# Two graph networks on one core: the second network's first-layer rows read in 32-token blocks and turned by VectorE's block transpose

### What is the reference?

```python
# x: (128, 64, 384) float32, adj: (128, 64, 64), W*: (2, 384, 384)
x = _layernorm(x + _L0_gnn_ref(x, adj, ...))     # first (gated) network, two layers
x = _layernorm(x + _L1_gnn_ref(x, adj, ...))     # second (softmax) network, two layers

def layer(h, ...):                               # one layer of the second network
    u = einsum('bid,bjd->bij', h, h) / sqrt(D)
    a = softmax(u, axis=-1)
    delta = a * adjacency_matrix
    attn = delta / (sum(delta, axis=-1) + 1e-10)
    hl, hs, hr = h @ wl.T + b_l, h @ ws.T + b_s, h @ wr.T + b_r
    ctx = (attn * upper) @ hl + diagonal(attn) * hs + (attn * lower) @ hr
    return relu((ctx - mean) / sqrt(var + 1e-12) * g + beta)
```

### What was edited?

The rows of layer 0 of the second network are no longer read as 128 tokens by 384 features. They are read so that partition `32q + t` holds token `t` of each of sixteen 32-token blocks, features `96q` to `96q + 95`, in four DMAs. One VectorE transpose of 32x32 blocks, 128x512 in all, then fills a `turn` bank, with the feature `96q + 32k + p` on partition `32q + p`. The rows of the first-layer weights are loaded in the same order. VectorE issues three such transposes for each unit of layer 0; TensorE's twelve are gone there. Those of layer 1 stay. The residual `x_res` is read from HBM in the plain order and no longer copied from `x_in`.

```diff
+def flip(dve, sh, s, k, bank):
+    blocks = sh.x_blocks[s][:, :, k * QUAD:(k + 1) * QUAD]
+    return dve.transpose(sh.turn[bank][:].rearrange("p (b t) -> p b t", b=TOK // QUAD), blocks)
...
+    x1_b = x1.rearrange("(i s b t) (q f) -> i s q t b f", s=STREAMS, b=TOK // QUAD, t=QUAD, q=QUADS)
...
             def next_weights(n):
-                sp.dma_start(next_stage[n % 2][:], next_w[n][0].rearrange("(k p) o -> p k o", p=P))\
-                    .then_inc(next_stage_in[n], 16)
+                rows = next_w[n][0].rearrange("(q k p) o -> q p k o", q=QUADS, k=KO)
+                for q in range(QUADS):
+                    sp.dma_start(next_stage[n % 2][quarter(q)], rows[q]).then_inc(next_stage_in[n], 16)
...
                 for unit in range(UNITS):            # the first network's tensor program
-                    if not more:
-                        next_turn(0)
-                        next_turn(1)
...
                     else:
-                        next_turn(2)
                         next_scores()
...
                 if turn_next:                        # the first network's vector program
                     turn_lo(i, unit + 1, 2)
+                if not more:
+                    next_flip(0)
+                    next_flip(1)
                 mask_scores(i, unit)
                 if not more:
                     next_turn_lo(0)
+                    next_flip(2)
...
             def load_x(i, s):
-                sp.dma_start(x_in[s][:], x_v[i, s]).then_inc(x_loaded[s], 16)
+                for q in range(QUADS):
+                    sp.dma_start(sh.x_blocks[s][quarter(q)], x_b[i, s, q]).then_inc(x_loaded[s], 16)
...
-                    sp.wait_ge(x_loaded[s], 16 * (i + 1))
-
                     wait(sp, summed, i * (STREAMS * NT) + (s + 1 - STREAMS) * NT)
-                    sp.dma_start(x_res[s][:], x_in[s][:]).then_inc(x_copied[s], 16)
+                    sp.dma_start(x_res[s][:], x_v[i, s]).then_inc(x_copied[s], 16)
...
+                    turn_next = layer_of(unit + 1) == 1
...
-                    if more:
+                    if turn_next:
                         turn_block(i, unit + 1, 0)
                         turn_block(i, unit + 1, 1)
                     values(i, unit, 9)
-                    if more:
+                    if turn_next:
                         turn_block(i, unit + 1, 2)
...
+            def flip_block(i, unit, k):
+                s = unit % STREAMS
+                dve.wait_ge(x_loaded[s], 16 * QUADS * (i + unit // UNITS + 1))
+                if k < 2:
+                    dve.wait_ge(prob_lo_ready, nth(i, unit - 1, 2, 1))
+                else:
+                    dve.wait_ge(ht_ready, nth(i, unit, KO, k - 2))
+                flip(nc.vector, sh, s, k, (unit * KO + k) % 2).then_inc(turned, 1)
...
                 probabilities_lo(i, unit)            # up_to_contexts
+                if flip_next:
+                    flip_block(i, unit + 1, 0)
+                    flip_block(i, unit + 1, 1)
                 biased_value(i, unit, 7)
                 biased_value(i, unit, 8)
                 if more:
                     turn_lo(i, unit + 1, 0)
+                    if flip_next:
+                        flip_block(i, unit + 1, 2)
                     turn_lo(i, unit + 1, 1)
```

More of the change, by code:

```diff
@@ L20 @@
 RING = 4
+QUAD = 32
+QUADS = P // QUAD
 BIG = 1e30
@@ L72, in __init__ @@
         self.z = [sb(f"z{s}", [P, NT, self.HC]) for s in range(STREAMS)]
+        self.x_blocks = [b[:].rearrange("p t h -> p (t h)").rearrange("p (b f) -> p b f", b=TOK // QUAD)
+                         for b in self.x_in]
         self.bias = sb("bias", [P, 3, layers, H])
@@ L96, in three_products, with quarter @@
     return ((H_hi, W_hi), (H_hi, W_lo), (H_lo, W_hi))
+def quarter(q):
+    return slice(q * QUAD, (q + 1) * QUAD)
+def flip(dve, sh, s, k, bank):
+    blocks = sh.x_blocks[s][:, :, k * QUAD:(k + 1) * QUAD]
+    return dve.transpose(sh.turn[bank][:].rearrange("p (b t) -> p b t", b=TOK // QUAD), blocks)
 def symmetric_scores(pe, sh, s):
@@ L280, in one_pass @@
                         sp.wait_ge(stored[s], 16 * 2)
-                        sp.dma_start(x_in[s][:], x1_v[0, s]).then_inc(sh.x_loaded[s], 16)
+                        for q in range(QUADS):
+                            sp.dma_start(sh.x_blocks[s][quarter(q)], x1_b[0, s, q]).then_inc(sh.x_loaded[s], 16)
                 for s in range(STREAMS):
@@ L391, in contexts @@
                     mm.then_inc(work_full, 1)
[L393 to L402, removed]
             def next_scores():
@@ L451, in next_weight_hi @@
             def next_weight_hi(n):
-                act.wait_ge(next_stage_in[n], 16)
+                act.wait_ge(next_stage_in[n], 16 * QUADS)
                 act.wait_ge(work_full, used(PASSES - 1, value_use(STREAMS - 1, NT - 1)))
@@ L704, in turn_lo, with next_flip @@
                                         ALU.subtract).then_inc(ht_ready, 1)
+            def next_flip(k):
+                dve.wait_ge(sh.x_loaded[0], 16 * QUADS)
+                if k < 2:
+                    dve.wait_ge(turn_read, nth(PASSES - 1, UNITS - 1, KO, KO - 1))
+                else:
+                    dve.wait_ge(sh.ht_ready, k - 1)
+                flip(nc.vector, sh, 0, k, k % 2).then_inc(sh.turned, 1)
             def next_turn_lo(k):
@@ L933, in softmax_layers @@
     x_v = x1.rearrange("(i s t p) h -> i s p t h", s=STREAMS, t=NT, p=P)
+    x_b = x1.rearrange("(i s b t) (q f) -> i s q t b f", s=STREAMS, b=TOK // QUAD, t=QUAD, q=QUADS)
     out_v = out.rearrange("a n h -> (a n) h").rearrange("(i s t p) h -> i s p t h", s=STREAMS, t=NT, p=P)
@@ L1047, in one_pass @@
                 for s in range(STREAMS):
-                    sp.wait_ge(x_loaded[s], 16 * (i + 1))
                     wait(sp, summed, i * (STREAMS * NT) + (s + 1 - STREAMS) * NT)
-                    sp.dma_start(x_res[s][:], x_in[s][:]).then_inc(x_copied[s], 16)
+                    sp.dma_start(x_res[s][:], x_v[i, s]).then_inc(x_copied[s], 16)
                     if not last:
                         sp.wait_ge(turned, nth(i, s, KO, KO - 1))
-                        sp.wait_ge(x_copied[s], 16 * (i + 1))
                         load_x(i + 1, s)
@@ L1082, in turn_block @@
             def turn_block(i, unit, k):
[L1084 to L1089, removed]
+                s = unit % STREAMS
+                pe.wait_ge(z_ready, i * (STREAMS * NT) + NT * (s + 1))
                 if k < 2:
@@ L1095, in turn_block @@
                 for t in range(NT):
-                    mm = pe.transpose(bank[:, t * P:(t + 1) * P], src[:, t, k * P:(k + 1) * P], eye)
+                    mm = pe.transpose(bank[:, t * P:(t + 1) * P], z[s][:, t, k * P:(k + 1) * P], eye)
                 mm.then_inc(turned, 1)
@@ L1530, in up_to_contexts @@
                 more = not (last and unit == UNITS - 1)
+                flip_next = more and layer_of(unit + 1) == 0
                 for j in range(3, 6):
@@ L1597, in _ @@
             biased_value(0, 0, 6)
+            flip_block(0, 1, 0)
+            flip_block(0, 1, 1)
             biased_value(0, 0, 7)
@@ L1601, in _ @@
             turn_lo(0, 1, 0)
+            flip_block(0, 1, 2)
             turn_lo(0, 1, 1)
```

### What did one profiled run look like?

How to read it: one execution, slowest core, us unless ns; L and a number is a source line. 1 busy time by engine, 2 the same in 40 slices (tenths; PEclk the granted TensorE clock), 3 DMA queues, 4 the chain that set the end, 5 groups by cost and what they waited for, 6 DMA issues and landing times.

```text
span 1762.3 us, 30629 instructions
## 1 busy us (share of the span) xinstructions
PE 1692.4 (96%) x9856; PEld 1599.4 (91%) x9856; DVE 1261.4 (72%) x2736; ACT 883.7 (50%) x1785; POOL 826.2 (47%) x848
## 2 busy tenths in 40 slices
PE   7999999999999999999789999999999999999994
PEld 6989889888888989988789999999999999999994
DVE  4587685857768586776866867768677686776766
ACT  4545455464544646455444464454544545544542
POOL 5143242424324243332555646666465664656635
PEclk9999999999999999999999999999999999999997
DMA  7014021020301202030120020200202012020200
GB/s 224 1 31 152 6 85 34 24 89 7 113 6 35 84 24 89 6 113 17 63 93 1 21 92 21 92 0 23 90 21 92 0 48 65 21 92 0 75 2 36
DMA packets 76357, 91.98 MB, mean 52 GB/s; under 512 B 29600, under 2 KB 67488, under 8 KB 76320
## 3 DMA queue, kind: packets, MB, share of 16 engines
q1 hardware_dynamic: 76320, 91.51, 15.8%
HBM read 53.75 MB, written 25.17 MB: 45 GB/s over the span
## 4 chain that ended last, share of the span: by engine, by line
PE 38%; issue 37%; POOL 16%; DVE 4%; ACT 2%; SPq 1%; POOLq 0%; DMA 0%; ACTq 0%; DVEq 0%
PE b_work L1135 24%; PE b_work L1147 5%; POOL b_ht L599 3%; POOL g_qv_lo L617 3%; POOL s_v_lo L1317 3%; PE b_work L355 2%; PE b_turn L1096 2%; PE b_score_ps L105 2%; POOL b_z L1341 1%; PE b_score_ps L369 1%; PE b_work L379 1%; POOL g_keep_l L612 1%; POOL g_sigma L626 1%; POOL g_a_nat L613 1%; POOL b_z L1343 1%
## 5 line engine op out<-in xcount | busy, mean ns | idle before, releaser
L1135 PE MATMUL b_work<-b_w_hi,b_ht 128*128 128x384 f32 x2304 | 613.3, 339 | 2.2 <-DVE s_own L1579 2.0
L1135 PEld LDWEIGHTS b_work<-b_w_hi,b_ht 128*128 128x128 f32 x2304 | 418.8, 188 | 2.6 <-DVE s_own L1579 2.1
L1135 PE MATMUL b_work<-b_w_lo,b_ht 128*128 128x384 f32 x1152 | 385.7, 335 | 0.0
L355 PE MATMUL b_work<-b_ht,b_w_hi 128*128 128x512 f32 x1152 | 357.7, 392 | 10.1 <-DVE b_w_lo L692 10.1
L1317 POOL TENSOR_TENSOR s_v_lo<-s_v_full,s_v_hi 128x384 fp32r<-128x384 f32 x256 | 248.0, 985 | 197.8 <-ACT s_v_hi L1230 197.3
L617 POOL TENSOR_TENSOR g_qv_lo<-g_v_full,g_qv_hi 128x384 fp32r<-128x384 f32 x128 | 133.1, 1059 | 369.1 <-ACT g_qv_hi L492 369.1
L355 PEld LDWEIGHTS b_work<-b_ht,b_w_hi 128*128 128x128 f32 x1152 | 216.1, 189 | 51.9 <-issue 10.1
L355 PE MATMUL b_work<-b_ht,b_w_lo 128*128 128x512 f32 x576 | 225.7, 392 | 0.0
L1135 PEld LDWEIGHTS b_work<-b_w_lo,b_ht 128*128 128x128 f32 x1152 | 217.1, 188 | 0.0
L715 DVE TENSOR_TENSOR g_qv_lo<-b_work,g_qv_hi 128x512 fp32r<-128x512 f32 x192 | 128.8, 687 | 118.1 <-ACT g_qv_hi L480 116.2
L379 PE MATMUL b_work<-b_w_hi,b_ht 128*128 128x384 f32 x768 | 206.4, 336 | 0.0
(11 more groups left out here) (139 smaller groups left out, 3228.8 us busy)
## 6 DMA issues: line engine op xcount, KB each, us to landing
b_x_in<-in_x_t SPq DMA_DIRECT2D x16, 768.0 KB, 7.1
g_x_res<-in_x SPq DMA_DIRECT2D x16, 768.0 KB, 7.7
x<-b_z SPq DMA_DIRECT2D x16, 768.0 KB, 4.0
b_x_in<-x SPq DMA_DIRECT2D x16, 768.0 KB, 5.1
s_x_res<-b_x_in SPq DMA_DIRECT2D x16, 768.0 KB, 6.2
out<-b_z SPq DMA_DIRECT2D x15, 768.0 KB, 3.6
b_a_tr<-in_adj_t SPq DMA_DIRECT2D x64, 64.0 KB, 3.3
g_a_nat<-in_adj SPq DMA_DIRECT2D x32, 64.0 KB, 2.4
```

Source lines behind the costliest of these rows:

```text
L355: mm = pe.matmul(bank[:], w, h, start=(n == 0), stop=(n == len(pairs) - 1))
L1135: mm = pe.matmul(bank[:, 0:H], h, w, start=(n == 0), stop=(n == len(pairs) - 1))
```

### How fast was the old version?

| | us |
|---|---|
| time, median of 3 (lowest to highest) | 1763.65 (1763.06 to 1764.72) |
| the profiled execution's own time | 1764.14 |
| its span | 1762.3 |
| TensorE matmul busy | 1692.4 (96%) |
| VectorE busy | 1261.4 (72%) |
| ScalarE busy | 883.7 (50%) |
| GpSimd busy | 826.2 (47%) |
| mean granted TensorE clock | 0.991 |

### What happened to the run time?

Change in run time: +0.56%.

| | before | after |
|---|---|---|
| time, median (lowest to highest), us | 1763.65 (1763.06 to 1764.72) | 1773.52 (1772.96 to 1774.55) |
| profiled execution's own time / its span, us | 1764.14 / 1762.3 | 1773.70 / 1771.9 |
| TensorE / VectorE busy, us | 1692.4 / 1261.4 | 1679.4 / 1287.6 |
| mean granted TensorE clock | 0.991 | 0.989 |

The ratio is 1.0056, 95% interval 1.0045 to 1.0067: 9.9 us slower. TensorE lost 13 us of work and VectorE gained 26, and the program became longer. Two lines of the page after show the smaller TensorE share and the chain of work that ended last, of which VectorE now holds 13%, where it was 4%.

What follows compares the result with a forecast made beforehand. It took a chain over VectorE, ScalarE and GpSimd, not TensorE, to set the passes, so their savings become waits. 1763.65 + 1 (change of networks) + 0 gave near 1764.5 us, range 1755 to 1773.

Steps and rivals of the forecast that it cites:

- the three outcomes: Whole kernel: chances 0.30 faster by over 0.2%, 0.40 within, 0.30 slower.
- TensorE's saving in the fourth unit of each pass would be lost: Fourth unit: TensorE comes 1.3 us earlier, VectorE leaves its stretch when it did before; the saving turns into waits.
- A flip was put at 0.65 us: VectorE: one flip estimated from the pitch of other 128x512 operations, 1.29/2 = 0.65 us; three make 1.95 us.
- the 1.3 us saved in this next unit becomes more waiting too: Unit after the fourth: TensorE's last context waits for GpSimd's last four subtractions, so the 1.3 us saved becomes waiting.
- within about 0.3 us: Fourth unit: three flips fill VectorE's 2.25 us of gaps, so it leaves when before, within about 0.3 us.
- fourth and first unit together win nothing: Both savings of a pass, 2.6 us, turn into waits at the ring and for GpSimd; seven passes win about nothing.
- The change of networks: Between the two networks: VectorE has a backlog, so three flips there cost about 1 us.
- The first flips inside the second network: First flip of the second network: TensorE's 5.7 us wait only moves to the scores, adding 0.
- a flip would take 1.2 us: Slower side: a 1.2 us flip adds 1.6 us per pass, 11 us, giving 1775 us; no chance of its own.
- VectorE would pack better in the fourth unit: Faster side: 1.3 us kept in seven fourth units, 9 us, giving 1755 us; no chance of its own.
- A lower clock: Slower side: longer TensorE waits may lower the granted clock; no size or chance of its own.

### Why the prediction missed: VectorE was late into the contexts of the first unit

The forecast was 1764.5 us, range 1755 to 1773, with the three outcomes nearly even; 1773.52 us lies just outside, and the way was slower by 0.56%. A flip is one block transpose on VectorE; three of them, for stream 0 of the next pass, stand in the fourth unit of a pass and three, for stream 1, in the first unit of the next. The fold is the pair of matmuls with which TensorE begins each unit.

**What held.** The forecast said that TensorE's saving in the fourth unit of each pass would be lost, because GpSimd's last low halves of the next unit's values come when a chain over VectorE, ScalarE and GpSimd lets them, and TensorE does not set it. From the fold of the fourth unit to the end of those subtractions it takes 53.32 us before and 53.44 us after. With the flips of stream 0 alone the fourth unit took 26.06 us for 26.90 and the next 28.54 for 27.71: the sum stayed at 54.6 us, and that kernel took 1765.05 us against 1763.55. In the change the fourth unit wins 0.82 us, and TensorE then waits 0.51 us at the ring of PSUM banks and 1.10 us for GpSimd (0.78 before). A flip was put at 0.65 us; from the start of two of them to the next operation it is 1.23 us (1298.60 to 1299.83), 0.62 us each, so the price was right. The Trainium skill's "Vector Engine (DVE) Microarchitecture Reference", section 3.8 "The reshape front-end and per-opcode configuration", says that the transposing front end is pipelined to sustain one element per cycle per lane. The trace agrees: a flip takes 726 ns (median), and the other operations of 128x512 among VectorE's costliest groups take 675 to 749 ns on average.

**The step that failed** is "the 1.3 us saved in this next unit becomes more waiting too ... and seven passes win about nothing". It followed TensorE and GpSimd through the first unit of a pass and put nothing for what three flips do to VectorE there. VectorE had been following the context products closely: before, it read the first context 0.42 us ahead of the fold that ends the unit. The flips add about 1.9 us and the gaps take only part of it. In the fourth unit VectorE had idled 2.25 us between the low halves of the probabilities and the tenth value, and this stretch grew only from 7.56 to 7.77 us; in the first unit it had idled 1.70 us, and the same stretch grew from 7.02 to 7.78. After the change it read the first context 0.55 us behind the fold. That read frees the PSUM bank that the first value product of the second unit needs: the product started 0.63 us after the fold before and 1.22 us after it with the flips, 0.05 us behind the end of the read. So TensorE, which had already waited for GpSimd, waited again, and the second unit, in which no flip stands, went from 26.87 to 27.78 us. This is the main cause: VectorE, made late by the flips of the first unit, holds up the second, 7 x 0.91 = 6.4 of the 9.9 us. With the flips of stream 1 alone the kernel took 1770.27 us, 6.7 over the kernel before, and the second unit 27.78. With the flips kept and some 1.2 us of statistics cut from VectorE in the first unit the kernel took 1766.82 us, 2.65 above the kernel before on the same chip where the change is 9.9 above it, and the second unit 26.89; the same cut in the kernel before was worth nothing (1764.07 against 1764.17).

**Smaller terms.** In the fourth unit VectorE was forecast to be done with the tenth value when it was before, "within about 0.3 us"; counted from the fold it is 0.2 us later. That fourth and first unit together win nothing was right too, but they take 0.13 us more, 0.9 us in seven passes. The change of networks was put at 1 us. The first fold after it came 1.4 us later in the change, 1.9 us with the flips of stream 0 alone, but 0.5 us with the cut statistics, where the program up to there is that of the change, and 0.5 us also without any flip. So the runs allow from nothing to some 2 us, and leave it open whether this term was right. The first flips inside the second network were forecast to cost nothing, and their unit is 0.15 us longer (36.59 for 36.44); without any flip it took 36.50.

**Rivals named.** That a flip would take 1.2 us and so cost 11 us, 1775 us in all, comes near the measured time for the wrong reason: it took 0.62. That VectorE would pack better in the fourth unit and save 9 us did not happen: that unit became 0.82 us shorter, and the next gave it back. VectorE kept a gap of 0.61 us there, because the high half of the first turned bank comes from ScalarE, which had first waited 2.51 us for a value that VectorE, busy with the flips, added late. A lower clock was no cause in the passes: in the two stretches from 1300 to 1340 and from 1340 to 1370 us, a first and a second unit, the granted clock is 1.00 with the flips. The new memory traffic was no cause either. The trace has 107,989 packets for 76,357, and the Trainium skill's "DMA: Bandwidth & Descriptors", table Specifications, puts the smallest transfer for line rate at 512 bytes, so pieces of 384 are below it. Yet with all of the change but the flips, in even smaller pieces of 128 bytes, the kernel took 1763.65 us against 1763.55. The trace agrees with a load that is hidden: in the change the last rows for a pass are issued by 1577.2 us, land in at most 9.6 us, and are first flipped at 1628.16 us.

### What carries over to other kernels?

Before work is moved to an engine with 72% busy time, follow that engine through each unit in which it would stand, up to the operation that frees a buffer for the next unit, and compare that instant with the moment the freed buffer is wanted; here the bank had been free for 0.43 us when it was wanted, against 1.9 us of new work. A wait of TensorE for one engine need not absorb the lateness of another: the unit that ends at a wait for GpSimd hid TensorE's gain, and let VectorE's delay pass into the next unit. Milestones that recur once per unit, such as the starts of the two folding matmuls here, tell in which unit the time changes, often one where the diff has no line.

### What did the runs show of the hardware?

The block transpose of 128x512 float32 from SBUF, in runs of 32 elements, into PSUM takes 726 ns (median of 48), hardly more than an operation on two tensors of the same shape (689 ns on average for the subtractions that make `ht_lo`). In bare engine time it is a poor exchange: a set of three takes VectorE 1.9 us, where TensorE's twelve took 1.3, both counted from start to start.

Behind waits of up to 1.2 us no set of twelve score matmuls in the kernels with flips took more than 1.70 us. Behind waits of 2.5 to 3.2 us TensorE's clock had sometimes fallen and sometimes not, so the length of the one wait does not tell. In the kernel with every flip doubled TensorE waited 2.53 us before its twelve score matmuls again and again. In one pass the scores then took 1.70 us at a granted clock of 1.00, in another 2.93 us at 0.50, and in others 2.39 and 2.61 us. After 3.14 us they took 2.49 us once and 2.93 us once, and 2.93 us is also what they took in the change after 5.09 us:

```profile
1321.82 1.70 PE L123 MATMUL b_score_ps<-b_ht 128*128 128x256 f32 x12 [2.53 <-DVE b_ht L1415]
...
1465.01 2.93 PE L123 MATMUL b_score_ps<-b_ht 128*128 128x256 f32 x12 [3.14 <-DVE b_ht L1415]
...
1662.90 2.93 PE L123 MATMUL b_score_ps<-b_ht 128*128 128x256 f32 x12 [2.53 <-DVE b_ht L1415]
```

```profile
892.73 2.93 PE L120 MATMUL b_score_ps<-b_ht 128*128 128x256 f32 x12 [5.09 <-DVE b_ht L1412]
```

The mean granted clock was 0.981 with doubled flips and 0.989 in the change, so the lower of the two levels, 1.2 for 2.4 GHz, was in force for short stretches only. The waits before the scores that the change added in its passes, 1.14 us at most, left the clock alone: the scores behind them took 1.69 or 1.70 us.
